# Padded rows of queries and keys: turned by TensorE and copied out of PSUM, with seven PSUM banks as one store

## The diff under test

The 12 transposing transfers of an attention go. In their place TensorE turns the padded rows in eight tasks of eight 128x128 transposes: four for the keys, which VectorE copies out of PSUM into `k_turned`, and four for the queries, which ScalarE copies into `q_t`. The keys of a pair of heads now stand in one row, so two plain transfers move `k_turned` into the two halves of `k_t`, whose other halves GpSimd clears once. The seven banks become one store: a task that needs two adjacent banks takes 0-1, 2-3 or 4-5, one that needs a single bank takes 6, 5, 4, or one beside a bank in use, and the wait is for the task that last held it. The causal `shifted` steps of 256 and 128 columns take one bank in place of two. `values` is issued for each step and no longer for two together. The scheduler's priorities and some costs are other ones, so the order on every engine differs.

```diff
-SMALL = 3
+BANKS = 7
+OPEN = 2
+THIRD = 1
 X1 = 3
-AHEAD = 0.8
-FEED = {"dve": 200.0, "act": 100.0}
+AHEAD = 1.2
+FEED = {"dve": 50.0, "act": 200.0}
...
-VALUES = ((1.85,) * 2, (1.65, 0.81))
+VALUES = ((1.0,) * 4, (1.0, 0.8, 0.58, 0.38))
...
+            do("pool", ("clear_z", i), 4.0)
...
-            do("pool", ("k_rows", s, layer, a), 2.45, ("act", ("part2", s, layer)), prior("sp", "rows", 2 * a),
+            do("pool", ("k_rows", s, layer, a), 2.45, ("act", ("part2", s, layer)), prior("pe", "turn_k", 2 * a), prior("pe", "turn_k", 2 * a + 1),
                None if before else ("pool", ("clear_k", 1)), ("pool", ("k_rows", s, layer, 0)) if a else None)
         do("pool", ("q_rest", s, layer), 1.7, ("act", ("part2", s, layer)), None if before else ("dve", ("clear_q", SET[s, layer])),
-           same_set("sp", "rows", 1), same_set("pe", "max_rows", GROUPS - 1), ("pool", ("k_rows", s, layer, 0)))
-        do("sp", ("rows", s, layer, 0), 6.0, ("pool", ("k_rows", s, layer, 0)), same_set("pe", "shifted", STEPS - 1, 1))
-        do("sp", ("rows", s, layer, 1), 6.0, ("act", ("parts_in_rows", s, layer)), ("pool", ("q_rest", s, layer)), ("sp", ("rows", s, layer, 0)))
-        do("sp", ("rows", s, layer, 2), 6.0, ("pool", ("k_rows", s, layer, 1)), ("sp", ("rows", s, layer, 1)))
+           same_set("pe", "max_rows", GROUPS - 1), ("pool", ("k_rows", s, layer, 1)))
+        for k in range(BLOCKS):
+            task = ("turn_k", s, layer, k)
+            do("pe", task, 0.5, ("pool", ("k_rows", s, layer, k // 2)), prior("sp", "rows"), take="small")
+            do("dve", task, 1.15, ("pe", task), give=task)
+            task = ("turn_q", s, layer, k)
+            do("pe", task, 0.5, ("act", ("parts_in_rows", s, layer)), ("pool", ("q_rest", s, layer)),
+               same_set("pe", "shifted", STEPS - 1, 1), take="small")
+            do("act", task, 1.03, ("pe", task), give=task)
+        do("sp", ("rows", s, layer), 4.0, *(("dve", ("turn_k", s, layer, k)) for k in range(BLOCKS)), same_set("pe", "shifted", STEPS - 1, 1))
...
-            first = {0: ("sp", ("rows", s, layer, 1)), 2 * BLOCKS: ("sp", ("rows", s, layer, 2))}.get(tile)
+            first = [("act", ("turn_q", s, layer, qb))] if tile < BLOCKS else []
+            if tile == 0:
+                first += [("sp", ("rows", s, layer)), None if last_in_set((s, layer)) else ("pool", ("clear_z", SET[s, layer]))]
             before = ("score", s, layer, tile - 1)
-            do("pe", task, SCORE["pe"][layer][qb], first, ("pe", before) if tile else None, take="small")
+            do("pe", task, SCORE["pe"][layer][qb], *first, ("pe", before) if tile else None, take="small")
...
-                   ("pe", before) if before else None, take="wide")
+                   ("pe", before) if before else None, take="small" if layer and kb >= 2 else "wide")
...
-            if i % 2 == 0:
-                continue
-            task = ("values", s, layer, i)
-            do("pe", task, VALUES[layer][kb // 2], *(("pool" if layer else "act", ("shifted", s, layer, j, half)) for j in (i - 1, i) for half in range(2)),
-               ("act", ("v", s, layer)) if i == 1 else None,
-               None if step == 1 else ("act" if kb == 1 else "pe", STEP_TASK[step - 2]))
+            task, made = ("values", s, layer, i), "pool" if layer else "act"
+            do("pe", task, VALUES[layer][kb], (made, ("shifted", s, layer, i, 0)), (made, ("shifted", s, layer, i, 1)),
+               ("act", ("v", s, layer)) if i == 0 else None,
+               None if step == 0 else ("act" if kb == 0 else "pe", STEP_TASK[step - 1]))
...
+    def room(take, banks, now):
+
+        free = [t <= now for t in banks]
+        pairs = [b for b in (0, 2) if free[b] and free[b + 1]]
+        if take == "wide":
+            return (pairs[0], pairs[0] + 1) if pairs else (4, 5) if THIRD and free[4] and free[5] else ()
+        singles = [b for b in (6, 5, 4) if free[b]] + [b for b in range(4) if free[b] and not free[b ^ 1]]
+        return (singles[0],) if singles else (pairs[-1],) if len(pairs) >= OPEN else ()
...
+        def shifted_in(bank, layer, kb):
+
+            width = TOKENS - P * kb if layer else TOKENS
+            if layer and kb >= 2:
+                return bank[:, 0:2 * width].rearrange("p (k n) -> p k n", k=2)
+            return bank[:, :, TOKENS - width:]
...
-        k_tok = sb("k_tok", [P, 2, BLOCKS, PAIRS, 2, ROWS], BF16)
+        k_tok = sb("k_tok", [P, BLOCKS, PAIRS, 2, ROWS], BF16)
+        k_turned = sb("k_turned", [P, PAIRS, TOKENS], BF16)
...
-        wide = [psum(f"wide{i}", [P, 2, 512]) for i in range(2)]
-        small = [psum(f"small{i}", [P, 512]) for i in range(SMALL)]
+        banks = psum("banks", [P, BANKS, 512])
...
-            bank, full, free, used = fill(task)
-            if used:
-                engine.wait_ge(free, used)
+            for earlier in plan.fills[task][2]:
+                freed(engine, earlier)
+            bank, full, _, _ = fill(task)
...
-                    layer, n_part = args
-                    if n_part == 0:
-                        if last_in_set((s, layer)):
-                            filled(sp, ("shifted", *last_in_set((s, layer)), STEPS - 1, 1))
-                        sp.wait_ge(ktok_ready[0][layer], s + 1)
-                    if n_part == 1:
-                        sp.wait_ge(qtok_ready[layer], s + 1)
-                        sp.wait_ge(q3_ready[layer], s + 1)
-                        for k in range(BLOCKS):
-                            sp.dma_start_transpose(out=q_t[SET[s, layer]][:, :, P * k:P * (k + 1)],
-                                                   in_=q_tok[SET[s, layer]][:, k, :, :].rearrange("p h r -> p (h r)")).then_inc(qt_landed[SET[s, layer]], 16)
-                    else:
-                        a = n_part // 2
-                        if a:
-                            sp.wait_ge(ktok_ready[1][layer], s + 1)
-                        for k in range(BLOCKS):
-                            sp.dma_start_transpose(out=k_t[SET[s, layer]][:, a, :, P * k:P * (k + 1)],
-                                                   in_=k_tok[:, a, k, :, :, :].rearrange("p h b r -> p (h b r)")).then_inc(kt_landed[a][SET[s, layer]], 16)
+                    layer = args[0]
+                    at = SET[s, layer]
+                    if last_in_set((s, layer)):
+                        filled(sp, ("shifted", *last_in_set((s, layer)), STEPS - 1, 1))
+                    for k in range(BLOCKS):
+                        freed(sp, ("turn_k", s, layer, k))
+                    for a in range(2):
+                        half = slice(ROWS * a, ROWS * (a + 1))
+                        sp.dma_start(k_t[at][half, a, :, :], k_turned[half, :, :]).then_inc(kt_landed[at], 16)
...
+                elif name == "clear_z":
+
+                    pool.drain()
+                    nc.gpsimd.memset(k_t[s][ROWS:P, 0, :, :], 0.0)
+                    pool.drain()
+                    nc.gpsimd.memset(k_t[s][0:ROWS, 1, :, :], 0.0).then_inc(z_cleared[s], 1)
...
+                elif name == "turn_q":
+
+                    layer, k = args
+                    if last_in_set((s, layer)):
+                        filled(act, ("shifted", *last_in_set((s, layer)), STEPS - 1, 1))
+                    bank, free = read(act, task)
+                    nc.scalar.activation(q_t[SET[s, layer]][:, :, P * k:P * (k + 1)],
+                                         bank[:, :].bitcast(BF16).rearrange("p (h n) -> p h n", h=PAIRS), ACT.Copy).then_inc(free, 1)
...
+                elif name == "turn_k":
+
+                    layer, k = args
+                    taken = before_in(PREPARATIONS, (s, layer))
+                    if taken:
+                        dve.wait_ge(kt_landed[SET[taken]], 32 * USE[taken])
+                    bank, free = read(dve, task)
+                    nc.vector.tensor_copy(k_turned[:, :, P * k:P * (k + 1)],
+                                          bank[:, :].bitcast(BF16).rearrange("p (h n) -> p h n", h=PAIRS)).then_inc(free, 1)
...
+                elif name in ("turn_k", "turn_q"):
+
+                    layer, k = args
+                    if name == "turn_k":
+                        pe.wait_ge(ktok_ready[k // 2][layer], s + 1)
+                        rows = k_tok
+                    else:
+                        pe.wait_ge(qtok_ready[layer], s + 1)
+                        pe.wait_ge(q3_ready[layer], s + 1)
+                        rows = q_tok[SET[s, layer]][:, :, :, :].rearrange("p t (h b) r -> p t h b r", b=2)
+                    bank, full = take(pe, task)
+                    dst = bank[:, :].bitcast(BF16)
+                    for pair in range(PAIRS):
+                        ins = nc.tensor.transpose(dst[:, P * pair:P * (pair + 1)], rows[:, k, pair, :, :].rearrange("p b r -> p (b r)"), id_b[:, :])
+                    ins.then_inc(full, 1)
                 elif name == "score":
 
                     layer, tile = args
```

(104 more changed lines are left out.)

21 lines of the change are left out of this document (8 added, 13 removed).

## The computation

```python
# x: (8, 512, 128) float32
z = layernorm(x)
zn = layernorm(z) * ln_scale + ln_bias
q, k, v = heads(zn @ w_qkv)                       # 16 heads of 8
att = softmax(q @ k.T / sqrt(8)); x = x + z + (att @ v) @ w_proj + b_proj
y = layernorm(x); h = rms(y, n1_w)
q, k, v = rms(heads(h @ wq.T), qn_w), rms(heads(h @ wk.T), kn_w), heads(h @ wv.T)
att = softmax(where(causal, q @ k.T / sqrt(8), -inf))
ao = (att @ v) @ wo.T; ao[:, :, :32] = 0; u = y + ao
xf = rms(u, n2_w); wts = top2_normalised(softmax(xf @ gate_w.T))
moe = wts[0]*o0(xf) + wts[1]*o1(xf) + wts[2]*o2(xf) + wts[3]*o3(xf)   # four small MLPs
moe[:, :, :32] = 0; out = x + u + moe
```

## Baseline

| | |
|---|---|
| median of three runs | 1105.82 us |
| the profiled execution's own time | 1107.46 us |
| its span | 1105.7 us |
| TensorE matmul busy | 994.8 us (90%) |
| TensorE weight load busy | 510.6 us (46%) |
| VectorE busy | 780.2 us (71%) |
| ScalarE busy | 776.0 us (70%) |
| GpSimd busy | 350.2 us (32%) |
| share of the chain that ended last: TensorE, ScalarE, issue, VectorE | 60%, 13%, 12%, 8% |
| mean granted clock of TensorE | 0.975 |

### Its profile

The page is one execution under the profiler, slowest core; times in us unless marked ns, Lnnn a source line. Parts: engine busy times, 40 slices in busy tenths (PEclk is TensorE's granted clock), DMA queues, the critical chain, the costliest instruction groups (busy, mean ns, idle before and its releaser), DMA issues.

```text
span 1105.7 us, 19260 instructions
## 1 busy us (share of the span) xinstructions
PE 994.8 (90%) x6724; PEld 510.6 (46%) x6834; DVE 780.2 (71%) x1792; ACT 776.0 (70%) x1101; POOL 350.2 (32%) x690
## 2 busy tenths in 40 slices
PE   3499879879999999999999999999999999999896
PEld 3233424434455545454455545554454354465354
DVE  3487896888778776977778776877768756656331
ACT  2356678648875788768886787767887967857652
POOL 6400223432253304351152313451224203334221
PEclk9689999989999999999999999999999999899999
DMA  3660045305070515106060425206051050060000
GB/s 102 116 113 1 10 72 98 70 12 104 6 119 1 97 29 94 32 10 116 1 125 1 87 39 81 45 11 115 1 102 14 13 102 11 5 121 2 1 9 12
DMA packets 215374, 58.09 MB, mean 53 GB/s; under 512 B 203882, under 2 KB 215279, under 8 KB 215279
## 3 DMA queue, kind: packets, MB, share of 16 engines
q1 hardware_dynamic: 215278, 56.85, 28.2%
HBM read 4.40 MB, written 2.10 MB: 6 GB/s over the span
## 4 chain that ended last, share of the span: by engine, by line
PE 60%; ACT 13%; issue 12%; DVE 8%; POOL 3%; POOLq 2%; DVEq 1%; another core or an unknown queue 0%; SPq 0%; DMA 0%; ACTq 0%
PE pv L1204 13%; PE wide L1250 11%; PE wide L1183 10%; PE small L1156 9%; ACT probs L836 7%; PE wide L1264 5%; DVE neg_max L981 5%; PE small L1085 4%; PE small L1159 2%; PE wide L1129 2%; PE small L1170 1%; PE small L1225 1%; ACT q_t L827 1%; DVE y L929 1%; PE small L1140 1%
## 5 line engine op out<-in xcount | busy, mean ns | idle before, releaser
L981 DVE TENSOR_REDUCE neg_max<-small 128x1 f32<-128x512 f32 (+3 forms) x1024 | 550.2, 585 | 161.2 <-PE small L1159 89.8
L836 ACT ACTIVATE probs<-wide 128x1024 f32<-128x1024 f32 (+3 forms) x512 | 413.7, 867 | 81.0 <-PE wide L1183 78.4
L1156 PE MATMUL small<-k_t,q_t 128*128 128x512 bf16 (+3 forms) x946 | 294.5, 345 | 25.5 <-DVE neg_max L981 19.3
L1183 PE MATMUL wide<-q_t,k_t 128*128 128x512 bf16 (+3 forms) x992 | 253.2, 342 | 24.4 <-ACT probs L836 15.2
L1204 PE MATMUL pv<-probs,v_one 128*32 128x512 f32 (+3 forms) x2048 | 206.6, 521 | 8.8 <-ACT probs L836 4.8
L1156 PEld LDWEIGHTS small<-k_t,q_t 128*128 128x128 bf16 x1024 | 98.4, 98 | 199.7 <-DVE neg_max L981 78.4
L711 POOL TENSOR_SCALAR_AFFINE_SELECT probs<-probs 128x256 f32<-128x256 f32 x256 | 104.2, 416 | 157.5 <-ACT probs L836 155.0
L1183 PEld LDWEIGHTS wide<-q_t,k_t 128*128 128x128 bf16 x1024 | 78.5, 98 | 114.3 <-ACT probs L836 55.3
L702 POOL CAST q_tok<-neg_max 128x16 bf16<-128x16 f32 x64 | 20.0, 313 | 308.1 <-DVE neg_max L981 307.6
L1159 PE MATMUL small<-mask_qk,id_b 128*128 128x128 bf16 x512 | 108.3, 220 | 1.5 <-issue 0.2
L1204 PEld LDWEIGHTS pv<-probs,v_one 128*32 128x32 f32 x2048 | 55.3, 109 | 109.3 <-issue 87.9
(11 more groups left out here) (135 smaller groups left out, 1056.9 us busy)
## 6 DMA issues: line engine op xcount, KB each, us to landing
x<-in_L_attn_z_dram SPq DMA_DIRECT2D x8, 256.0 KB, 2.9
k_t<-k_tok SPq DMA_TRANSPOSE x128, 3.4
out_dram<-x SPq DMA_DIRECT2D x8, 256.0 KB, 2.3
q_t<-q_tok SPq DMA_TRANSPOSE x64, 3.4
room<-in_L_ffn_e_l_dram SPq DMA_DIRECT2D x2, 256.0 KB, 3.3
room<-in_L_ffn_e_up_dram SPq DMA_DIRECT2D x2, 128.0 KB, 2.4
room<-in_L_ffn_e_w_dram SPq DMA_DIRECT2D x2, 128.0 KB, 2.3
room<-in_L_ffn_e_l_dram SPq DMA_DIRECT2D x2, 128.0 KB, 2.8
```

Of the source, the lines that this page charges most:

```text
L836: nc.scalar.activation(probs[:, step % RING, 2 * half:2 * half + 2, c0:], bank[:, :, c0:], ACT.Exp).then_inc(free, 1)
L981: ins = nc.vector.tensor_reduce(neg_max[:, SET[s, layer], qb, h:h + 1], bank[:, 0:width], AX.X, ALU.max, negate=True)
L1156: ins = nc.tensor.matmul(bank[:, 0:width], q_t[SET[s, layer]][:, h // 2, P * qb:P * (qb + 1)], k_t[SET[s, layer]][:, h % 2, h // 2, 0:widt ...
L1183: ins = nc.tensor.matmul(bank[:, k, c0:], k_t[SET[s, layer]][:, k, pair, P * kb:P * (kb + 1)], q_t[SET[s, layer]][:, pair, c0:], start=Tru ...
```

## Measured

Change in run time: +7.3%.

The changed kernel takes 1187.1 us (median of four runs, 1183.64 to 1187.98) against 1105.87 us before: a ratio of 1.0728, 95% interval 1.0705 to 1.075. It is slower by 81 us, past the top of the forecast range.

A forecast was written before the change was run, and what follows sets the result against it. The prediction took TensorE to bound the kernel where the change acts. Its sum was 1105.8 + 67 for turns - 7 for an earlier start - 42 for the store and its companions, about 1124 us, with a range of 1082 to 1162.

The forecast's parts named there:

- the right bound: Where the change acts, TensorE bounds the kernel: between 200 and 1000 us only 46 us of 800 are free.
- the exchange of transfers for turns: On TensorE, 1,024 added 128x128 turns replace the transposing transfers: estimated at 55 to 80 us, 67 in the sum.
- the store and its companions: One store of seven banks, narrow causal steps in one bank and values by step cut TensorE's waits: 35 to 45 us back.
- earlier start: At the first attention, taken as the only one waiting for the transposing transfers: it starts 5 to 8 us earlier.
- the room of two engines at 75%: Between 200 and 1000 us, ScalarE has room for 65.5 us of evictions and VectorE for copies near 70 us.
- The faster case: On TensorE, turns fill latency behind handoffs: 85 us back against 60 added, about 1080 us; chance of faster by over 0.2% 0.30.

## Afterwards

### Why the prediction was wrong

The prediction said slower, and named the right bound, but its size was off: 18 us of loss where 81 were measured. Three terms of its sum failed: 67 us for the exchange of transfers for turns, 42 us back from the store and its companions, and 7 us back from an earlier start.

- **The bound.** It took TensorE as the bound, with 46 of 800 us free. The runs bear this out: 1,024 more turns of 128x128 in the kernel before, with nothing else changed, took it from 1105.7 to 1157.1 us, 50 ns for each turn.
- **The main cause** of the measured time is the turns in place of the transposing transfers. Put back alone, with one store and values by step kept and the order fitted anew, the transfers give 1096.4 us, 91 us less than the changed kernel's 1187.1. With the two rings of banks, the turns alone, with their order fitted anew, cost 103 us (1209.2 against 1105.8). The transfers ran on DMA engines that were busy for a share of 0.3 only, ahead of their use. By the Trainium skill (VectorE: DVE Perf Modes, Rules for kernel authors), a 128x128 transpose goes to TensorE if a PSUM destination is acceptable, and to the DMA crossbar otherwise. Here the turned rows are needed in SBUF and had to be copied out of PSUM, so by that rule they belong to the crossbar, and the measured 1096.4 against 1187.1 us agree.
- **The price of the exchange was mis-sized.** It was put at 67 us, for TensorE's turns alone; the exchange costs 91 to 103. As extra work in runs of 24 without a copy or a transfer behind them, as many turns cost 51; in eights, as the changed kernel has them, they fill 72.3 us of TensorE's time. VectorE's copies were put near 70 us and took 41.7. But the end of the kernel was charged nothing for them: the copies were said to fit into the room of two engines at 75%, and the handoffs had no term. With every turn kept and seven eighths of the copying gone from the third attention on, in an order fitted to that, the time is 1166.7 us, 20 less. With 784 turns gone as well it is 1140.7 us, 26 less. The 44 us that still lie above 1096.4 hold what was left whole (the first two attentions, an eighth of the others), a first row maximum that comes 3 us later (51.8 us in place of 48.6), and the 128 handoffs from TensorE through a bank to a copy and a transfer. How these divide was not tried. How much of the 20 us is the new order and how much the copies is not shown either.
- **The return from the store was mis-sized too.** It was put at 35 to 45 us. The store, the narrow steps in one bank and the values by step together gave 9.4 us with the transfers (1096.4 against 1105.8) and 22 us with the turns (1187.1 against 1209.2), each with what the search for an order may have added. TensorE was idle for 85 us with the transfers and the one store, against 102 us in the kernel before with 1,024 more turns, so some waits did go. The prediction counted the values issued step by step only as waits taken away, but TensorE's busy time in these products is 230 to 233 us in every kernel that has them so and 205 to 207 us with pairs. What that costs in the end was not tried by itself.
- **Which of the two failed more** depends on the path. With the store first, the return is 33 us short and the exchange 24; with the turns first, the exchange is 36 us short and the return 20. The earlier start makes up the other 7.
- **The earlier start**, the third term that failed, was put at 5 to 8 us and did not come; the first row maximum is at 56.6 us in place of 50.5. While GpSimd clears `k_t`, two times 3.5 us, VectorE's four passes that apply the first norm last 7.38 us in place of 1.11, and the first key rows are written 6.4 us later. The prediction gave the clearings no price, and no run moved them.
- **The corrected sum**: 1105.8, less 9 for the store and its companions, plus 91 for the turns in their place, is 1187 (or 1105.8 plus 103 less 22, by the other path).
- **The faster case** rested on turns that fill latency behind handoffs. It fell: of 57.6 us of new busy time for the 1,024 extra turns, 51.4 reached the end.
- **What stood in the files.** The end that each kernel's own scheduler computes is 1094.2 us before and 1143.3 after, 49 us apart; a forecast of 18 us stood against that too. The other 32 us appear only where turns and the one store come together: those kernels end 39 to 44 us after their plan, the others 11 to 15. Why is open.

### What to carry to other kernels

Before work moves from transfers to an engine, look at whether the transfers end anyone's wait; if the engine that receives the work is the one that bounds the kernel, count its streaming time in full and add the evictions and the handoffs, even when the evicting engines stand at 75%. In a kernel whose lists are ordered ahead of time, taking a cost away in the old order says little: the same thinned turns and copies gave back 13 us in the old order and 46 in one fitted to them. Fit the unthinned kernel anew as well, or the search's own gain is counted as the work's. Try both corners of a change made of two parts: here one part gained 9 us and the other lost 91.

### What was not expected of the hardware

- A turn of 128x128 bf16 is recorded with a mean of 219 to 226 ns, but costs 50 ns in a run of 24 (51.4 us for 1,024). The Trainium skill (VectorE: DVE Perf Modes, The three transpose paths) gives 390 ns for one on TensorE and 1,309 ns for the DMA path. The records here are shorter than the first, and neither decides the matter, since the transfer's time lay off the path.
- VectorE copied 1,024 bf16 elements out of PSUM in 682 ns where ScalarE took 1,033 ns for the same form, and VectorE itself 1,223 ns for a pass of 1,024 float32 with two operands. The first is 1.5 elements per ns, against 0.84 in that pass.
- Four VectorE passes over 128x128 float32 took 7.38 us while two clearings of 64x4096 bf16 ran on GpSimd, and 1.11 us where none did. In the kernel with two rings and turns it happened twice, to the first norm and to the second.
- Where TensorE's work was thinned in the old order, the granted clock of the four runs was 0.972 to 0.985 (0.987 to 0.989 with the full turns and thin copies in the same order), and the two runs at the lower clocks were 8 to 11 us longer than the other two. The lower clock may so have taken back a part of what the thinning gave.
